# Attention and expert kernel: peak copies from another queue, a new order on GpSimd, batches written out

## The chip, the cores and the metric

The kernel runs on one core of one Trainium2 chip. The metric is the time on the device in microseconds. The core's engines are named as in the profile: PE (matrix multiplication), DVE (vector), ACT (scalar), POOL (GpSimd) and SP (which here issues DMAs only). Each engine works through its own instructions in the order in which they are written and waits on semaphores for the others.

## The reference, cut to what matters

For 32 batches of 256 tokens of width 128 it computes a modulated layer norm, an attention with 16 heads of width 8 and a causal mask, a gated residual, a second modulated layer norm, and a mixture of 8 experts with the two best of each token.

```
h = layernorm(x) * (1 + ca) + sa
logits = q·k * scale + incidence(read_lines, write_lines) * decay ** distance * bias_scale
attn = softmax(causal(logits)); x = x + ga * (attn·v @ w_out.T + b_out)
h = layernorm(x) * (1 + cb) + sb
top_vals, top_idx = top_k(h @ Wg, 2)
x = x + gb * sum over the two experts of softmax(top_vals) * (silu(h W1[e]) * (h W2[e])) W3[e]
```

The "lines" are six exterior products of two projections of width 4 per head, divided by their norm.

## The kernel before, in words

There are three stages, `setup`, `attend` and `experts`; the change touches `attend` alone.

`attend` is a software pipeline over the batches. On every engine a function `body(b, par)` holds what that engine does in iteration `b`, in 8 slots `p`; slot p is the pair of heads 2p and 2p+1 of batch `b`. Beside the heads of batch b, an iteration works ahead for later batches and behind for earlier ones: the first norm of b+4, keys, queries and lines of b+3, the split of lines of b+2, the row maxima ("prescores") of b+1, the residual and second norm of b-1 and b-2, the routing of b-2 and b-3. So iterations run from -4 to 35. `iterations` (line 98) writes out -4 to 3 and 28 to 35, and holds 4 to 27 in a hardware loop of 12 turns with two iterations each; there the value that a wait compares with is worked out in a register.

For a pair of heads the steps are: PE computes scores (L632 to L634), DVE adds the bias (L795), ACT takes the exponential (L1039), PE multiplies by the values (L661). The scores' buffer is single, so PE's scores of the next pair wait for the exponential.

A row's maximum must be taken off before the exponential. It comes from a first pass of scores (PE, L645 to L647; DVE's reduction, L807 and L812). POOL's `split_peaks` (L1176 to L1183) writes each maximum as three bf16 parts, PE turns them (job "max0" or "max1", L706), ACT copies them out negated (`peakT`, L1011), and SP's `load_peaks` (L587) copies them into three rows of the query matrix. Half 0 holds heads 0 to 7 and is prepared in the iteration before; half 1 holds heads 8 to 15 and is prepared in slots 0 to 3 of the batch itself. PE's `scores` waits for the copy in slots 0 and 4.

Keys, queries and lines are also split into three bf16 parts (high, middle, low) on ACT and POOL: `dim_part` (L1082, L1095, with remainders on POOL at L1146 and L1153) and `line_part` (L1067, L1072, with remainders at L1132 and L1137). SP stores the parts to HBM (`store_dims`, `store_lines`, L555) and reads them back as the rows of the matrices (`load_rows`, L580 to L582), half by half.

POOL also computes the lines (`crosses`, L1223 to L1234, and `line_values`, L1241 to L1251, from a root that ACT prepares at L1092), the decay of the lines (`decayed`, L1259), the inverse deviations of both norms (`inverse_std`, L1161 to L1167), and the scatter of routed tokens (L1210, four per batch, each an indirect DMA). ACT's `normalise` (L1105) uses the inverse deviation.

POOL's order within an iteration: slot 0 decay, inverse deviation of b-2; slot 1 split of half 1, first remainder of the lines; slot 2 crosses; slot 3 last remainder of the lines; slot 4 count, first scatter; slot 5 split of half 0, line values, first remainder of the dims, second scatter; slot 6 inverse deviation of b+4, third scatter; slot 7 numbering, last remainder of the dims, fourth scatter.

SP's order within an iteration: row loads of half 1 for b+1, peaks of half 1 for b, line stores for b+2, peaks of half 0 for b+1, row loads of half 0 for b+2, dims stores for b+3.

## Time and profile before

| | |
|---|---|
| median of 3 runs | 1283.97 us (1281.44 to 1284.43) |
| the profiled execution | 1275.63 us, its span 1273.9 us |
| busy share of the span | PE 79%, DVE 72%, POOL 67%, ACT 57% |
| first exponential of batch 0, of batch 4, of batch 28 | 96.00, 192.28, 845.15 us |
| end of the last head's work | about 943 us; experts and the final sum follow to 1273.9 |
| granted TensorE clock, mean | 0.958 |

A batch begins, in what follows, with ACT's exponential of its first pair of heads (L1039 in slot 0). The row of a stretch tells how long each engine was busy in it; the row of a wait tells which engine stood idle, and what ended that. "issue" in a row means that the engine waited for nothing that the profile shows.

### The profile page before, as it was taken

What the parts mean: (1) busy time and instruction counts of PE and PEld (TensorE: products, weight loads), DVE (VectorE), ACT (ScalarE), POOL (GpSimd) and SP (SyncE); (2) the same over time, 40 slices, a digit from 0 to 9 for tenths busy, and PEclk for the clock granted to TensorE, in tenths of its full rate; (3) what the DMA queues carried; (4) which work ended last, traced back from release to release, by engine and by line L of the source; (5) the groups of instructions that cost most, each with busy time, mean ns of one, the idle gap of its engine ahead of it and who ended that gap; (6) DMA issues with size and microseconds to landing.
All of it is one profiled execution on the core that took longest, in us unless ns stands there. A gap on an engine that the chain in (4) does not pass through costs nothing. (4 is left out here: it accounts for less than half of the span.)

```text
span 1273.9 us, 33824 instructions
## 1 busy us (share of the span) xinstructions
PE 1008.0 (79%) x9409; PEld 783.4 (61%) x9410; DVE 914.6 (72%) x2382; ACT 730.2 (57%) x1612; POOL 848.4 (67%) x1493
## 2 busy tenths in 40 slices
PE   2358898888888888888888888888760988888867
PEld 1246676666666666666666666667640777777653
DVE  6028898888988888887888988888844455555436
ACT  3436776766667677676766667666442444444430
POOL 7566678887778787787877878786332455555540
PEclk9999999999999999999999999999975999999988
DMA  9156555555446555555545456555213222222229
GB/s 282 31 149 182 142 142 157 153 146 147 130 132 169 141 145 140 137 149 150 157 131 149 128 139 170 141 137 159 75 35 128 65 74 73 73 74 73 69 81 353
DMA packets 205989, 169.09 MB, mean 133 GB/s; under 512 B 56944, under 2 KB 183408, under 8 KB 205808
## 3 DMA queue, kind: packets, MB, share of 16 engines
q1 hardware_dynamic: 194400, 143.21, 41.4%
q0 software_dynamic: 8704, 18.04, 4.7%
q10 hardware_dynamic: 2832, 7.20, 1.5%
q8 instruction: 25, 0.41, 0.1%
q14 instruction: 28, 0.23, 0.1%
HBM read 90.81 MB, written 76.78 MB: 132 GB/s over the span
## 5 line engine op out<-in xcount | busy, mean ns | idle before, releaser
L807 DVE TENSOR_REDUCE peak<-pre 128x6 f32<-128x768 f32 x256 | 243.2, 950 | 85.3 <-PE pre L647 83.4
L1039 ACT ACTIVATE PT<-sc 128x768 f32<-128x768 f32 x256 | 206.8, 808 | 152.2 <-DVE sc L795 148.8
L1528 POOL DMA_INDIRECT yab<-y_out,xt x136 | 130.2, 957 | 135.9 <-DVE y_out L1474 89.3
L632 PE MATMUL sc<-queries,KT 128*128 128x256 bf16 x512 | 142.3, 278 | 92.0 <-ACT PT L1039 43.9
L795 DVE TENSOR_TENSOR sc<-sc,tt 128x512 f32<-128x512 f32 x256 | 177.8, 694 | 36.9 <-PE sc L634 30.7
L828 DVE TENSOR_TENSOR tt<-inc,decay 128x512 f32<-128x512 f32 x256 | 173.8, 679 | 0.3 <-PE inc L621 0.3
L1210 POOL DMA_INDIRECT xg<-stage,slot_i x128 | 134.0, 1047 | 58.2 <-issue 38.1
L647 PE MATMUL pre<-causal,identb 128*128 128x256 bf16 x512 | 144.4, 282 | 0.0
L646 PE MATMUL pre<-KT,queries 120*128 120x256 bf16 x512 | 143.2, 280 | 0.0
L634 PE MATMUL sc<-identb,causal 128*128 128x256 bf16 x512 | 140.7, 275 | 0.0
L632 PEld LDWEIGHTS sc<-queries,KT 128*128 128x128 bf16 x512 | 50.0, 98 | 140.4 <-ACT PT L1039 75.2
L645 PE MATMUL pre<-KT,queries 120*128 120x128 bf16 x512 | 116.0, 226 | 16.4 <-DMA QI<-kq_rows 10.3
L1438 ACT ACTIVATE silu<-up 128x256 f32<-128x256 f32 x136 | 52.5, 386 | 107.4 <-PE up L1374 82.4
L1481 DVE TENSOR_TENSOR hid<-silu,up 128x256 f32<-128x256 f32 x136 | 57.1, 420 | 77.7 <-ACT silu L1438 41.7
L633 PE MATMUL sc<-queries,KT 128*128 128x128 bf16 x512 | 112.8, 220 | 0.0
L621 PE MATMUL inc<-QI,KT 128*128 128x128 bf16 x1024 | 100.8, 222 | 0.0
L1223 POOL TENSOR_TENSOR outer<-lines 128x256 f32<-128x256 f32 x128 | 88.9, 726 | 7.5 <-ACT lines L1003 7.5
L1390 PE MATMUL y<-w,hidT 128*128 x544 | 85.6, 280 | 8.4 <-ACT hidT L1448 6.4
L661 PE MATMUL pv<-PT,VP 128*32 128x256 f32 x1024 | 88.1, 408 | 1.2 <-ACT PT L1039 1.2
L621 PEld LDWEIGHTS inc<-QI,KT 128*128 128x128 bf16 x1024 | 79.8, 99 | 3.2
L1390 PEld LDWEIGHTS y<-w,hidT 128*128 128x128 f32 x544 | 71.7, 192 | 12.6 <-issue 12.5
L1474 DVE TENSOR_SCALAR y_out<-y,xt 128x128 f32<-128x128 f32 x136 | 47.0, 345 | 44.3 <-PE y L1390 30.5
(263 smaller groups left out, 2819.6 us busy)
## 6 DMA issues: line engine op xcount, KB each, us to landing
KT<-kq_rows SPq DMA_DIRECT2D x64, 480.0 KB
queries<-kq_rows SPq DMA_DIRECT2D x64, 336.0 KB
kq_rows<-dim_part SPq DMA_DIRECT2D x64, 192.0 KB, 2.2
kq_rows<-line_part SPq DMA_DIRECT2D x64, 144.0 KB
QI<-kq_rows SPq DMA_DIRECT2D x64, 144.0 KB
xt<-xg SPq DMA_DIRECT2D x136, 65.0 KB
kq_rows<-dim_part SPq DMA_DIRECT2D x64, 128.0 KB, 2.2
kq_rows<-line_part SPq DMA_DIRECT2D x64, 96.0 KB
```

What stands on the lines that cost most here:

```text
L621: last = nc.tensor.matmul(inc[:, n, t, :], KT[par][:, h, blk], QI[par][:, h, blk], start=True, stop=True)
L632: nc.tensor.matmul(sc[:, n, 0:T], KT[par][:, h, 0:P], QF[par][:, h, :], start=True, stop=False)
L634: last = nc.tensor.matmul(diagonal(sc, n), causal[:], identb[:].unsqueeze(1).broadcast_to([P, 2, P]), start=False, stop=True)
L646: nc.tensor.matmul(pre[:, n, P:3 * P], QF[par][0:TOP, h, P:T], KT[par][0:TOP, h, :], start=False, stop=False)
L647: last = nc.tensor.matmul(diagonal(pre, n), identb[:], causal[:].unsqueeze(1).broadcast_to([P, 2, P]), start=False, stop=True)
L795: nc.vector.tensor_tensor(diag, diag, tt[p % 2][:], ALU.add).then_inc(added.sem, 1)
L807: nc.vector.reduce_max(peak[half][:, i:i + 2, 0:3], pre[:, :, 0:3 * P].rearrange("p n (g k) -> p n g k", g=3), AX.X)\
L828: nc.vector.tensor_tensor(tt[p % 2][:], inc[:], decay[:, 2 * p:2 * p + 2, :].unsqueeze(2).broadcast_to([P, 2, NT, P]), ALU.mult).then_inc( ...
L1039: nc.scalar.activation(PT[p % 4][:], sc[:, :, 0:3 * P], ACT.Exp).then_inc(exped.sem, 1)
L1210: nc.gpsimd.indirect_dma_start(xg[0:E * CAP, :], bass.IndirectOffsetOnAxis(slot_i[:, t, k:k + 1], 0), stage[par][:, t, k, :], None).then_i ...
L1390: last = nc.tensor.matmul(y[r % 2][:, 0:D], hidT[r % 2][:, m * P:(m + 1) * P], w3[:, span(e, 1), m, :].rearrange("p e d -> p (e d)"), star ...
L1528: nc.gpsimd.indirect_dma_start(yab, bass.IndirectOffsetOnAxis(xt[r][:, D:D + 1].bitcast(i32), 0), y_out[r % 8][:], None).then_inc(y_sent[r ...
```

## The change

It moves the issue of the peak copies from SP to ACT: after its copy of the maxima ACT waits for that copy to end and issues the DMA. SP's body is then row loads of half 1 for b+1, dims stores for b+2, line stores for b+2, row loads of half 0 for b+2.

It changes the order on POOL: slot 0 decay; slot 1 split of half 1, last remainder of the dims (of b+2, before it was at the end of the iteration before), inverse deviation of b-2, first remainder of the lines; slots 2 and 3 as before; slot 4 count, first scatter; slot 5 split of half 0, second scatter, line values; slot 6 third scatter, inverse deviation of b+4, first remainder of the dims, fourth scatter; slot 7 numbering.

On ACT the normalisation of b-2 moves from slot 1 to slot 2, behind the middle part of the lines, and the middle part of the dims from slot 6 to slot 7.

In the iterations below 0 (`filling`) DVE does the crosses, line values, decay and remainders in place of POOL, and ACT takes the middle part of the lines in slot 1.

All 40 iterations are written out, and no wait compares with a register. The helpers `crosses`, `line_values`, `decayed` and the remainders move, unchanged in what they compute, to where both engines can call them.

```diff
 def iterations(engine, body):
-    for b in range(-4, 4):
-        body(b, b % 2)
-    with engine.Fori(2, NB // 2 - 2) as i:
-        body(i * 2, 0)
-        body(i * 2 + 1, 1)
-    for b in range(NB - 4, NB + 4):
+    for b in range(-4, NB + 4):
         body(b, b % 2)
...
+        def line_remainder(eng, ops, jb):
+            wait(eng, line_high, jb)
+            ops.tensor_tensor(line_rest[:], line_val[:], line_part[:, 0, :], ALU.subtract).then_inc(line_rested.sem, 1)
...
+        def dim_last(eng, ops, jb):
+            wait(eng, dim_mid, jb)
+            ops.tensor_tensor(dim_part[:, 2], dim_rest[:], dim_part[:, 1], ALU.subtract).then_inc(dim_low.sem, 1)
+        def filling(b):
+            return isinstance(b, int) and b < 0
...
-                def load_peaks(jb, par, half):
-                    hold(used[f"max{half}"], jb)
-                    sp.dma_start(QF[par][TOP:TOP + 3, 8 * half:8 * half + 8, :], peakT[half][:]).then_inc(peak_loaded[half].sem, 16)
                 def body(b, par):
                     if live(b + 1):
                         load_rows(b + 1, 1 - par, 1)
-                    if live(b):
-                        load_peaks(b, par, 1)
                     if live(b + 2):
+                        store_dims(b + 2, par)
                         store_lines(b + 2, par)
-                    if live(b + 1):
-                        load_peaks(b + 1, 1 - par, 0)
-                    if live(b + 2):
                         load_rows(b + 2, par, 0)
-                    if live(b + 3):
-                        store_dims(b + 3, 1 - par)
...
+                def fill(b, p):
+                    if p == 0 and live(b + 2):
+                        decayed(dve, nc.vector, b + 2)
+                        dim_last(dve, nc.vector, b + 2)
+                    if p == 1 and live(b + 2):
+                        line_remainder(dve, nc.vector, b + 2)
+                        line_last(dve, nc.vector, b + 2)
+                    if p == 3 and live(b + 3):
+                        crosses(dve, nc.vector, b + 3)
+                    if p == 5 and live(b + 3):
+                        line_values(dve, nc.vector, b + 3)
+                        dim_remainder(dve, nc.vector, b + 3)
...
                         nc.scalar.activation(peakT[half][:], B[0:24, 0:T], ACT.Copy, scale=-1.0).then_inc(done, 1)
+                        wait(act, used[name], jb)
+                        settle(act, act_settled)
+                        act.dma_start(QF[par][TOP:TOP + 3, 8 * half:8 * half + 8, :], peakT[half][:])\
+                           .then_inc(peak_loaded[half].sem, 16)
...
+                        if p == 1 and filling(b) and live(b + 2):
+                            line_second(b + 2)
...
-                        if p == 1 and live(b - 2):
+                        if p == 2 and live(b + 2) and not filling(b):
+                            line_second(b + 2)
+                        if p == 2 and live(b - 2):
                             normalise(b - 2, shift2, rs2, nb2, xhat2, ready["norm2"], normed2)
...
-                        if p == 6 and live(b + 3):
+                        if p == 7 and live(b + 3):
                             wait(act, dim_rested, b + 3)
                             nc.scalar.activation(dim_part[:, 1], dim_rest[:], ACT.Copy).then_inc(dim_mid.sem, 1)
...
+                        if p == 0 and live(b + 2) and not filling(b):
+                            decayed(pool, nc.gpsimd, b + 2)
                         if p == 1 and live(b):
                             split_peaks(b, 1)
+                        if p == 1 and live(b + 2) and not filling(b):
+                            dim_last(pool, nc.gpsimd, b + 2)
+                        if p == 1 and live(b - 2):
+                            inverse_std(b - 2, var2, mv2, ve2, nm2, norm_step2, rs2, rstd2, nb2, shift2, normed2)
+                        if p == 1 and live(b + 2) and not filling(b):
+                            line_remainder(pool, nc.gpsimd, b + 2)
...
                         if p == 4 and live(b - 3):
                             count_run(b - 3)
                             scatter_ready(b - 3)
+                            scatter(b - 3, 1 - par, 0)
                         if p == 5 and live(b + 1):
                             split_peaks(b + 1, 0)
+                        if p == 5 and live(b - 3):
+                            scatter(b - 3, 1 - par, 1)
+                        if p == 5 and live(b + 3) and not filling(b):
+                            line_values(pool, nc.gpsimd, b + 3)
+                        if p == 6 and live(b - 3):
+                            scatter(b - 3, 1 - par, 2)
                         if p == 6 and live(b + 4):
                             inverse_std(b + 4, var, mv1, ve1, nm1, norm_step, rs1, rstd, nb1, shift, normed)
+                        if p == 6 and live(b + 3) and not filling(b):
+                            dim_remainder(pool, nc.gpsimd, b + 3)
+                        if p == 6 and live(b - 3):
+                            scatter(b - 3, 1 - par, 3)
```

## Rows read from the trace of the kernel before

**Rows 1.** Windows, batches 4-27: us, busy PE, PEld, DVE, ACT, POOL; PEclk, DMA, GB/s
```profile
192.28:845.15 652.87, 559.48 (x5980) 432.06 (x5979) 554.41 (x1393) 447.51 (x890) 523.77 (x985) 0.98 0.53 145
```

**Rows 2.** Windows, batches 3, 12, 13, 14 and 28, same columns
```profile
167.62:192.28 24.66, 22.68 (x254) 18.09 (x252) 22.43 (x59) 18.46 (x37) 18.61 (x38) 1.00 0.60 158
...
409.61:438.17 28.56, 23.65 (x250) 18.11 (x249) 23.24 (x59) 18.68 (x37) 21.59 (x42) 0.94 0.50 134
...
438.17:464.49 26.32, 23.10 (x253) 17.95 (x253) 22.83 (x59) 18.65 (x39) 22.05 (x42) 1.00 0.56 154
...
464.49:491.65 27.16, 22.48 (x250) 17.47 (x249) 23.22 (x59) 18.58 (x38) 21.59 (x42) 1.00 0.52 141
...
845.15:872.52 27.37, 23.62 (x248) 18.31 (x247) 22.19 (x55) 17.87 (x36) 21.55 (x40) 0.94 0.54 141
```

**Rows 3.** Waits in batches 4 to 27: us in total, times, longest
```profile
PE sc L632 <- DMA queries<-peakT: 34.8, 24, 2.2
...
ACT line_part L1067 <- POOL line_val L1259: 36.2, 24, 1.7
...
POOL newton L1241 <- ACT newton L1092: 37.4, 24, 1.9
...
POOL peak_part L1176 <- DVE peak L812: 19.7, 12, 2.2
```

**Rows 4.** Timeline, batch 12, half 1: start us, us, instruction [idle before <-releaser]
```profile
411.00 0.17 DVE L812 TENSOR_REDUCE peak<-peak 128x8 f32<-128x16 f32 x1
...
414.63 0.20 POOL L1176 CAST peak_part<-peak 128x16 bf16<-128x16 f32 x1
...
417.34 0.76 SPq L587 DMA_DIRECT2D queries<-peakT  x1
...
422.41 0.37 PE L632 MATMUL sc<-queries,KT 128*128 128x256 bf16 x1 [2.21 <-DMA queries<-peakT]
```

**Rows 5.** Timeline, batch 30, half 1: issue of the copy and scores
```profile
904.47 0.72 SPq L587 DMA_DIRECT2D queries<-peakT  x1
...
906.82 0.27 PE L632 MATMUL sc<-queries,KT 128*128 128x256 bf16 x1 [0.91 <-DMA queries<-peakT]
```

**Rows 6.** Timeline, ACT in batch 3
```profile
171.61 0.87 ACT L1105 ACTIVATE xhat<-x_all,nb,rs 128x128 f32<-128x128 f32 x2
...
174.17 0.81 ACT L1039 ACTIVATE PT<-sc 128x768 f32<-128x768 f32 x1 [1.69 <-DVE sc L795]
...
177.03 0.81 ACT L1039 ACTIVATE PT<-sc 128x768 f32<-128x768 f32 x1 [0.69 <-DVE sc L795]
...
183.17 0.81 ACT L1039 ACTIVATE PT<-sc 128x768 f32<-128x768 f32 x1 [0.26 <-DVE sc L795]
...
184.44 0.26 ACT L1092 ACTIVATE newton<-root 128x64 f32<-128x64 f32 x1
...
186.98 0.36 ACT L1011 ACTIVATE peakT<-bank 24x256 bf16<-24x256 f32 x1
...
188.50 0.63 ACT L1095 ACTIVATE dim_part<-dim_rest 128x512 bf16<-128x512 f32 x1 [1.16 <-POOL dim_rest L1146]
```

**Rows 7.** Instructions of line 587: ns min/median/max
```profile
L587 SPq DMA_DIRECT2D queries<-peakT x64: 698/748/941, 91.4 to 926.3; - x64
```

**Rows 8.** Timeline, POOL in batch 11: first and last step of the run
```profile
401.83 0.32 POOL L1241 TENSOR_TENSOR newton<-newton,norm_half 128x64 f32<-128x64 f32 x1 [1.21 <-ACT newton L1092]
...
408.20 0.20 POOL L1167 TENSOR_TENSOR nb<-nm,rs 128x2 f32<-128x2 f32 x1
```

**Rows 9.** Groups of the page: line, instruction xcount | busy us, mean ns | idle
```profile
L795 DVE TENSOR_TENSOR sc<-sc,tt 128x512 f32<-128x512 f32 x256 | 177.8, 694 | 36.9 <-PE sc L634 30.7
...
L1223 POOL TENSOR_TENSOR outer<-lines 128x256 f32<-128x256 f32 x128 | 88.9, 726 | 7.5 <-ACT lines L1003 7.5
```

**Rows 10.** Instructions of line 898: ns min/median/max
```profile
L898 DVE TENSOR_TENSOR stage<-stage,egap x32: 161/163/1489, 179.2 to 963.3; 128x2 f32<-128x2 f32 x32
```

**Rows 11.** DMA queue: packets, MB, share of 16 engines
```profile
q14 instruction: 28, 0.23, 0.1%
```

More of the change, by code:

```diff
@@ L521, in attend, with slots, crosses @@
             .rearrange("p k (t x) -> p k t x", t=NT)[:, :, :, 0:2 * triple]
+        def slots(par, kq, rows):
+            if rows == "raw":
+                return kq_rows[par][kq, RAW0:TOP].rearrange("(s r) h t -> (r h) s t", s=NS)
+            main = kq_rows[par][kq, 0:RAW0].rearrange("(s r) h t -> r h s t", s=NS)
+            main = main[0:DH] if rows == "dims" else main[DH:NM]
+            return main.rearrange("r h s t -> (r h) s t")
+        def crosses(eng, ops, jb):
+            wait(eng, used["lines"], jb)
+            wait(eng, crossed, jb - 1)
+            settle(eng, crosses_settled)
+            for n in range(2):
+                p1 = lines[:, n].rearrange("p t (i h) -> p t i h", h=H)
+                p2 = lines[:, 2 + n].rearrange("p t (j h) -> p t j h", h=H)
+                for t in range(NT):
+                    last = ops.tensor_tensor(
+                        outer[:, NT * n + t].rearrange("p (i j) h -> p i j h", i=PD),
+                        p1[:, t].unsqueeze(2).broadcast_to([P, PD, PD, H]), p2[:, t].unsqueeze(1).broadcast_to([P, PD, PD, H]),
+                        ALU.mult)
+            last.then_inc(outered.sem, 1)
+            wait(eng, outered, jb)
+            wait(eng, squares, jb - 1)
+            wait(eng, line_turn, jb - 1)
+            by_kind = outer[:].rearrange("p (k t) f h -> p k t f h", k=2)
+            ops.tensor_tensor(cross_first, by_kind[:, :, :, 1:4, :], by_kind[:, :, :, 4:13:4, :], ALU.subtract)
+            for r, (f0, f1) in enumerate(((11, 14), (13, 7), (6, 9))):
+                last = ops.tensor_tensor(cross_last[:, :, :, r, :], by_kind[:, :, :, f0, :], by_kind[:, :, :, f1, :], ALU.subtract)
+            last.then_inc(crossed.sem, 1)
@@ L555, in spread @@
                         sp.dma_start(dst[:, s0:s0 + count], src).then_inc(done, 16)
-                def store_dims(jb, par):
-                    hold(dim_low, jb)
-                    for kq in range(2):
-                        spread(slots(par, kq, "dims"), dim_part[:, :, kq], kq, dims_stored.sem)
                 def store_lines(jb, par):
@@ L569, in store_lines, with store_dims @@
                         spread(slots(par, kq, "decayed")[:, :, half], line_part[:, :, 2 * T + kq * P:2 * T + (kq + 1) * P], kq, lines_stored.sem)
+                def store_dims(jb, par):
+                    hold(dim_low, jb)
+                    for kq in range(2):
+                        spread(slots(par, kq, "dims"), dim_part[:, :, kq], kq, dims_stored.sem)
                 def load_rows(jb, par, half):
@@ L1097, in body, with line_second @@
                             normalise(b + 4, shift, rs1, nb1, xhat, ready["norm"], normed)
+                def line_second(jb):
+                    wait(act, line_rested, jb)
+                    nc.scalar.activation(line_part[:, 1, :], line_rest[:], ACT.Copy).then_inc(line_mid.sem, 1)
                 def normalise(jb, shift, rs, nb, xhat, read, done):
@@ L1256, in decayed @@
-                def decayed(jb):
-                    wait(pool, used["lineT"], jb)
-                    nc.gpsimd.tensor_tensor(
-                        line_val[:, 2 * T:3 * T].rearrange("p (n k) -> p n k", n=2),
-                        line_val[:, 0:2 * T].rearrange("p (n k) -> p n k", n=4)[:, 0:4:3, :],
-                        v["line_decay"][:], ALU.mult).then_inc(line_decayed.sem, 1)
                 pool.wait_ge(init, 1)
```

104 lines of the change are left out of this document (36 added, 68 removed).

## Prediction

> **What bounds the kernel now.** I read the windows by stage first. The stretch of batches 4 to 27 is one steady regime: 652.87 us, so 27.20 us a batch [rows 1], more than half of the span. No engine is full there (PE 86%, DVE 85%, POOL 80%, ACT 69%), so it is held by waits between engines that each run in a fixed order. I therefore read single batches next [rows 2]. Batch 3, the last before the loop, has the work of a full batch and takes 24.66 us; batch 13 takes 26.32 and batch 14 27.16 at a granted clock of 1.00, batch 12 takes 28.56 at 0.94. Batch 28 is written out and still takes 27.37 us: the loop is not what costs the 2.5 us, some engine has fallen behind.
>
> The waits say which [rows 3]: PE waits 34.8 us for the copies of the maxima (24 times, so the longer one in every batch), ACT 36.2 us for POOL's decayed lines (all 24 batches). In batch 12 the second half's maximum is ready at 411.17, but POOL begins to split it at 414.63, without idle time before it: it was finishing the batch before, then the decay and an inverse deviation. SP issues the copy at 417.34 and PE starts the scores at 422.41 after 2.21 us of idling [rows 4]. From issue to scores that is 5.07 us, behind SP's row loads in the same queue; with no loads about, in batch 30, it is 2.35 us [rows 5].
>
> POOL has little to spare. Of 27.20 us its two real waits, for the maxima and for the root, take (37.4 + 19.7) / 24 = 2.38 us [rows 3], so its own work with the small gaps between steps is 24.82 us. No order of that work gives a shorter period.
>
> **The change, part by part.** I work out a new period T for a steady batch, counted from the first exponential (ACT L1039), with batch 3 as the pattern, since there POOL was not late. Batch 3 starts at 167.62 [rows 2].
>
> *Splits first, last remainder of the dims after them.* POOL's split of half 1 comes ahead of the dims' last remainder and the inverse deviation, which are the larger part of its 3.46 us of lateness in rows 4. The decay moves up past the remainder too, so ACT's wait for it (36.2 / 24 = 1.5 us) goes. What is late next: PE's own first and second slots, which end no sooner than in batch 3 (6.55 us to the third exponential, 174.17 - 167.62 [rows 6]); I take 0.2 us off for row loads that SP, no longer held by the peaks, issues earlier: 6.35. SP's store of the dims goes out later by about that lateness, 3 us, and its line stores and half-0 loads stand behind it; those wait for POOL's last line remainder anyway, which comes later still, so it costs nothing. If that cover went, PE would wait up to 3 us for its rows.
>
> *Peaks from ACT's queue.* SP loses a 0.75 us issue [rows 7] and, what matters more, no longer holds its loads back until a maximum is out. ACT gains it twice a batch: wait for its own copy to end (0.1 us more than the overlap now), issue 0.75, hand-over 0.06, together 0.91 us. No ACT issue of this transfer is in the trace; nothing (if issuing hides) and 1.88 us (twice SP's longest, 0.94) are my bounds. I take 0.91, as the row is for the same transfer. Behind it on ACT stand, in slot 2, the second line copy, the normalisation that the change moves there (0.87, 0.80 with overlap) and the next exponential. ACT's free time in that slot was 0.69 us [rows 6], so the slot grows by 0.91 + 0.80 - 0.69 = 1.02 us, from 2.86 to 3.88. In slot 6 there is free time for it, since the second dims copy, which waited for POOL there 1.16 us, moves to slot 7.
>
> *Landing.* The copy of half 1 is now issued 7.5 us into the batch (6.35, an exponential of 0.81 and a copy of 0.36), and ACT lets the scores of slot 4 start at 11.1 (6.35 + 3.88 + 0.81 and a hand-over). It may take 3.6 us. Bounds from rows: 2.35 and 5.07. I take 2.9, near the low end, because nothing stands ahead of it in its own queue. Then it hides.
>
> *From there to the next batch.* Third to fifth exponential: 6.14 in batch 3, less 0.4 of ACT's lateness that DVE's small steps had already cost, 5.75. To the end of ACT's root and POOL's start: 184.44 + 0.26 - 183.17 + 0.08 = 1.61 [rows 6]. POOL's run from there to the deviation holds one scatter, the line values, the dims' remainder and an inverse; now the order is other, the sum the same: 408.40 - 401.83 = 6.57 [rows 8]. Then ACT's second dims copy (0.63) and normalisation (0.87), 1.42 with overlaps, stand before the next exponential. T = 6.35 + 3.88 + 5.75 + 1.61 + 6.57 + 1.42 = 25.6 us. POOL's 24.8 fits under it, barely: the peak wait is removed and a wait of ACT for POOL's dims remainder becomes the last one.
>
> *Clock.* In about every second batch of the loop PE, after long stretches of steady work, is granted 1.2 in place of 2.4 GHz for a short while (0.94 as batch 12's mean); batch 12 against batch 14 is 1.4 us for two batches [rows 2], 0.7 a batch. PE will not be the last to end in as many places, so I take 0.4, between 0 and 0.7. A batch then takes 26.0.
>
> *Sum.* 24 batches x (27.20 - 26.0) = 28.8. Batch 28 loses its lag, about 2.0. Batches 2 and 3 had no lag and get the longer slot 2: -1.5 together.
>
> *Fill.* The four batches before the first exponential run a chain of single steps; crosses, line values and remainders go from POOL to DVE, which is idle there. POOL takes 0.73 us for each of four products of 128x256; DVE's nearest row is 0.69 for twice that size [rows 9]. At half the price the products save 1.5 us in a pass and the line values and remainders, under 4 of the 6.57 us in rows 8, some 1.6; less about 1 where ACT's own copies end later than the products, that is 2 a pass and 6 for three. Against it DVE's steps come between its maxima of batch 0. I take 4.5; bounds 1 and 9.
>
> *No loop.* A register step beside a wait lies under other work. Written-out code must be fetched: one small DVE step of 32 took 1.49 us in place of 0.16, in the loop's first turn, where its code is new [rows 10]; queue 14 brings 28 packets of code in the whole run now [rows 11]. Some 44 more packets for 22 batches, stalled at that rate, cost 2 to 3 us: -3.0. Bounds 0 and 32 (a stall per batch on the path).
>
> Total 28.8 + 2.0 - 1.5 + 4.5 - 3.0 = 30.8. The profiled execution took 1275.63 us (its span 1273.9), so 1244.8; the median is 8.3 us above that run, 1284.0 - 30.8 = 1253.
>
> **Rivals.**
> 1. *Cheap issue.* ACT's issue hides and T falls to POOL's floor of 24.8, 25.2 with the clock: 24 x 2.0 + 2 = 50 less, 1234. For it: ACT is only 69% busy. Against: slot 2 is local, and POOL would need to run without any wait.
> 2. *A wait takes the place.* With an issue of 1.9 us, or POOL's root wait kept, T is 26.6 and 27.0 with the clock: 24 x 0.2 + 2 = 7 less, 1277. For it: POOL's order leaves 0.8 us of margin, and ACT now waits for POOL directly before the first exponential.
> 3. *Late landing, slower than before.* The row loads are in flight when both halves' copies go out, and SP's loads for half 0 now leave earlier, at about that time. If each copy takes 5.07 us, half 1 is 1.44 us late; half 0 is issued near 20.2 + 1.44 (slot 6, 186.98 - 183.17 after the fifth exponential, plus its copy), lands at 26.7, and the first exponential follows PE's scores and DVE's sum (0.69 [rows 9], PE about as long), some 1.46 later: T = 28.2, 28.6 with the clock, 34 us more than now: 1318. It decides from a landing of about 4.4 us, where T is 26.8. Against it: the 2.35 row.
>    The Trainium skill (page "DMA: Bandwidth & Descriptors", section "Issuing engines are not separate DMA queues") speaks for this one: transfers started by different engines end on the same 16 DMA engines and interleave, so another issuer saves issue time only. The DMA share of 0.53 in rows 1 leaves room for either reading. By that rule alone the sum would lose the whole gain of the landing and be this rival's.
> 4. *Code loading, slower.* Two stalls of 1.33 us in every batch on the path: 61 us more than my sum less the 3 counted, 1311. It cancels the gain from about 25 stalls, one a batch. Against: batch 3, written out, has 24.66.
>
> **How the numbers follow.** Forecast 1253 (1240 to 1266) with a chance of 0.50; rival 1 0.17; rival 2 0.20; rival 3 0.08; rival 4 0.05. The range 1230 to 1274 leaves out the lowest part of rival 1, the upper part of rival 2, and rivals 3 and 4, 2 in 10. About 0.3%, 3.9 us, is what a measurement of this kernel can tell from none. Faster by more: 0.50 + 0.17 + most of rival 2, 0.84; within it 0.05; slower 0.11.
>
> **What would show it.** Right: the period falls to 25.3 to 26.3; POOL starts the split of half 1 within 0.5 us of the maximum; PE's wait for the peaks is mostly gone; ACT waits for POOL's dims remainder in slot 7, and slot 2 is nearly 4 us. The first exponential comes at 91 to 92 instead of 96. Wrong: a wait of PE for the copies at 5 us from issue (rival 3), stretched small steps beside code packets (rival 4), or slot 2 no longer than now (rival 1).

## The result, and the profile after

The changed kernel takes 1314.58 us (median of 10 runs, 1303.05 to 1327.14), the kernel before, run beside it, 1282.08 (10 runs, 1279.70 to 1285.71): 1.0236 of the time before, interval 1.0195 to 1.0276. It is slower by 2.4%, where 1253 us, faster by 2.4%, was forecast. All ratios here are taken over the runs within 1.5% of a kernel's fastest, so they are not quite the quotients of the medians. The profiled execution took 1322.97 us (span 1321.2), 8.4 above the median, and is read against the 1275.63 of before, which is 6.5 below its own.

Windows of the changed kernel by stage (columns as in [rows 1]): to the first exponential, batches 0 to 3, batches 4 to 27, and the rest.

```profile
0.00:95.64 95.64, 37.59 (x152) 27.17 (x154) 52.89 (x140) 32.31 (x58) 28.70 (x66) 1.00 0.62 171
95.64:202.96 107.32, 88.48 (x945) 70.00 (x947) 83.66 (x184) 67.82 (x131) 70.00 (x136) 0.95 0.50 132
202.96:880.15 677.19, 568.22 (x5980) 439.53 (x5973) 552.42 (x1393) 442.89 (x889) 521.95 (x985) 0.96 0.54 141
880.15:1321.20 441.05, 334.14 (x2346) 261.99 (x2338) 245.96 (x718) 183.29 (x536) 194.83 (x257) 0.89 0.34 100
```

Batches 4 to 27 take 677.19 us against 652.87 [rows 1], 28.22 against 27.20 a batch. Of the 47.3 us between the two profiled executions 24.3 lie there, 11.0 in batches 0 to 3 (96.28 before, from the table of times) and 12.3 behind batch 28 (428.75 before); the first exponential comes 0.4 us earlier, not 4.5. Some 15 of the 47.3 us come from the choice of the executions, since the medians differ by 32.5.

One batch, split into its 8 slots at the starts of ACT's exponentials, tells where. The mean length of each slot over batches 4 to 27, in us, for both kernels and for those experiments that the argument needs most:

| kernel | 0 | 1 | 2 | 3 | 4 | 5 | 6 | 7 | batch |
|---|---|---|---|---|---|---|---|---|---|
| before | 4.28 | 2.42 | 2.78 | 4.27 | 4.08 | 2.63 | 3.42 | 3.33 | 27.20 |
| changed | 3.60 | 3.60 | 3.85 | 2.71 | 3.41 | 2.64 | 2.94 | 5.46 | 28.22 |
| e9_few_rows | 2.84 | 3.46 | 3.85 | 2.87 | 3.35 | 2.64 | 2.94 | 4.29 | 26.25 |
| e1_held | 2.62 | 5.26 | 3.89 | 2.90 | 3.30 | 2.64 | 2.94 | 3.92 | 27.46 |
| e2_sp_peaks | 2.61 | 4.52 | 2.92 | 4.43 | 3.16 | 2.68 | 3.00 | 3.88 | 27.19 |
| e8_apart_held | 2.62 | 4.58 | 3.85 | 4.58 | 4.46 | 2.64 | 2.94 | 3.91 | 29.58 |
| e10_sp0 | 2.61 | 4.62 | 3.85 | 3.19 | 3.18 | 2.64 | 2.94 | 3.90 | 26.94 |
| e15_half1_at_exp | 2.62 | 4.31 | 3.87 | 3.03 | 3.32 | 2.64 | 2.94 | 3.94 | 26.67 |

Half 1 did what was forecast: slots 3 and 4 together lose 2.23 us (6.12 against 8.35), slot 2 gains 1.07. The loss is at the border of the batches: slot 7 gains 2.13 us, and slot 0, though shorter than before, stays 1.0 us above the 2.62 of e1. Waits of PE in the changed kernel, batches 4 to 27 (us in total, times, longest), which answer to [rows 3]:

```profile
PE sc L692 <- DMA queries<-peakT: 45.3, 14, 7.7
PE sc L692 <- ACT PT L1119: 24.6, 55, 0.8
...
PE pre L705 <- DMA QI<-kq_rows: 3.9, 7, 1.1
```

Before, PE waited 24 times, for half 1's copy. Now it waits for half 0's, in 13 of 24 batches for 2.0 to 7.7 us (the fourteenth wait is 0.2 us long). Timeline of the changed kernel around half 0's copy for batch 15 (start, us, instruction, idle before and its releaser):

```profile
512.19 0.33 SPq L651 DMA_DIRECT2D KT<-kq_rows  x1
...
513.90 0.74 ACTq L1090 DMA_DIRECT2D queries<-peakT  x1
514.52 0.70 SPq L651 DMA_DIRECT2D KT<-kq_rows  x1
...
519.49 0.27 PE L692 MATMUL sc<-queries,KT 128*128 128x256 bf16 x1 [3.22 <-DMA queries<-peakT]
```

(L651 is a row load, L1090 a copy of maxima, L692 the first matrix multiplication of the scores.) SP issues half 0's row loads 1.71 us ahead of the copy (each L651 opens 960 KB: 480 of keys, 336 and 144 of queries), half 1's 0.62 us behind it, and PE starts the scores 5.59 us after the copy's issue. For batch 16, the same view:

```profile
542.90 0.74 ACTq L1090 DMA_DIRECT2D queries<-peakT  x1
...
545.27 0.27 PE L692 MATMUL sc<-queries,KT 128*128 128x256 bf16 x1
545.33 0.33 SPq L651 DMA_DIRECT2D KT<-kq_rows  x1
```

Here the loads go out 2.43 us behind the copy, and PE starts without a wait. The pattern holds over all 24 copies of this stretch, for batches 5 to 28. In the 13 late ones half 0's loads begin between 1.88 us ahead of the copy's issue and 0.59 us behind it, and PE starts 4.3 to 9.8 us after the issue. In the other 11 they begin 0.75 to 2.68 us behind, and PE starts 2.3 to 2.6 us after it.

The packets show where the time goes. The copy is 27 packets, 12,300 bytes in all. In those on time the first packet starts 1.39 to 1.40 us after the issue, and the last ends 1.65 to 1.76 us after it. In the late ones the first starts only 2.70 to 6.67 us after the issue, and the last ends 0.4 to 2.3 us later. So the copy mostly waits before its first packet, while the loads pass. The windows from the issue to the first packet, for batches 15 and 16 (the last two columns are the busy share of the DMA engines and GB/s):

```profile
513.90:517.10 3.20, 2.36 (x25) 2.05 (x22) 2.98 (x10) 1.68 (x3) 2.82 (x6) 1.00 0.89 232
542.90:544.29 1.39, 1.39 (x18) 1.35 (x16) 1.29 (x7) 0.10 (x1) 1.24 (x2) 1.00 0.06 8
```

Before the change SP itself issued the copy, and its row loads of half 0 stood behind it in its queue: the copy always went first. And half 1's loads followed those of half 0 by 9 us (at 5.4 us into the batch, behind the dims stores), where now they follow by about 2.

Half 1's copy for batch 16, where the loads are far away:

```profile
548.71 0.17 DVE L874 TENSOR_REDUCE peak<-peak 128x8 f32<-128x16 f32 x1
...
549.58 0.27 POOL L1264 CAST peak_part<-peak 128x16 bf16<-128x16 f32 x1
...
556.46 0.74 ACTq L1090 DMA_DIRECT2D queries<-peakT  x1
...
559.98 0.28 PE L692 MATMUL sc<-queries,KT 128*128 128x256 bf16 x1 [0.61 <-ACT PT L1119]
```

POOL begins 0.70 us after the maximum is done (3.46 in [rows 4]), and the last to release PE is ACT's exponential, not the copy.

### The profile page after: what moved, and what is told of

Same layout as the page of the kernel before. It is cut to its first block and busy times, and to the rows that moved or that the text cites. A ratio compares the mean times of both kernels' runs of the same rounds, so it can differ in the third digit from the quotient of the medians.

```text
span 1321.2 us, 31575 instructions
## 1 busy us (share of the span) xinstructions
PE 1028.4 (78%) x9409; PEld 798.7 (60%) x9410; DVE 934.9 (71%) x2432; ACT 726.3 (55%) x1612; POOL 815.5 (62%) x1443
## 5 line engine op out<-in xcount | busy, mean ns | idle before, releaser
L692 PE MATMUL sc<-queries,KT 128*128 128x256 bf16 x512 | 144.7, 283 | 106.5 <-DMA queries<-peakT 61.1
L694 PE MATMUL sc<-identb,causal 128*128 128x256 bf16 x512 | 143.6, 280 | 0.0
L692 PEld LDWEIGHTS sc<-queries,KT 128*128 128x128 bf16 x512 | 50.8, 99 | 150.1 <-ACT PT L1119 77.1
L1264 POOL CAST peak_part<-peak 128x16 bf16<-128x16 f32 x64 | 13.4, 210 | 147.0 <-DVE peak L874 146.8
L721 PE MATMUL pv<-PT,VP 128*32 128x256 f32 x1024 | 90.9, 420 | 0.7 <-ACT PT L1119 0.7
L536 POOL TENSOR_TENSOR outer<-lines 128x256 f32<-128x256 f32 x116 | 80.7, 729 | 0.0
```

What stands on the lines that cost most here:

```text
L692: nc.tensor.matmul(sc[:, n, 0:T], KT[par][:, h, 0:P], QF[par][:, h, :], start=True, stop=False)
L694: last = nc.tensor.matmul(diagonal(sc, n), causal[:], identb[:].unsqueeze(1).broadcast_to([P, 2, P]), start=False, stop=True)
```

## The experiments

Theory: half 0's copy is late because the change lets the row loads out beside it. Rivals: the written-out code stalls; the clock is a cause of its own; the new order on POOL and ACT costs the time; the copy is slow because ACT issues it.

### e9_few_rows: half 0's loads taken away

```diff
-                    sp.dma_start(KT[par][0:TOP, heads, :], kq_rows[par][0, :, heads, :]).then_inc(done, 16)
...
+                    few = half == 0 and jb >= 2
+                    n = 1 if few else TOP
+                    sp.dma_start(KT[par][0:n, heads, :], kq_rows[par][0, 0:n, heads, :]).then_inc(done, 16)
...
```

> The changed kernel with the row loads of half 0 cut from 960 KB to one row of each of the three matrices from batch 2 on (half 0 is then computed from old rows, so this part of the computation is left out). Theory (half 0's copy is late because the row loads of half 0, followed 2 us later by those of half 1, share the DMA engines with it): without them the copy lands 1.7 us after its issue unless half 1's loads meet it, PE's wait for the copies in batches 4 to 27 falls from 45 us to under 15, and a batch takes 25.5 to 26.3 us, the period that the prediction had. Rival (the copy is late because it is issued by ACT, whatever SP does, or the time is in the code or the clock): 27.5 to 28.5 us a batch.

1254.49 us, 0.9717 of before (0.9694 to 0.974). Windows of this kernel, batches 14 and 15:

```profile
461.84:487.78 25.94, 22.99 (x249) 17.73 (x249) 23.05 (x58) 18.31 (x38) 21.67 (x42) 1.00 0.51 139
487.78:513.37 25.59, 22.82 (x249) 17.79 (x249) 22.80 (x59) 18.20 (x38) 21.78 (x42) 1.00 0.39 106
```

From batch 13 on the period alternates between 25.6 and 25.9 us; the batches of 25.9 are those with one long step on DVE, which the point *No loop* below explains. In batches 5 to 11 every second copy was still late, by up to 2.5 us, when half 1's loads met it (9.2 us in six waits over all 24 batches). So the period of the forecast exists in this kernel, code and order on the engines included. What stands between is half 0's row loads, by either of two costs: the copy that they hold up, or the rows that PE waits for (e1).

### e14_few_rows1: half 1's loads taken away

```diff
-                    few = half == 0 and jb >= 2
+                    few = half == 1 and jb >= 2
```

> The changed kernel with the row loads of half 1 cut to one row of each of the three matrices from batch 2 on, those of half 0 kept (half 1 is then computed from old rows, so this part of the computation is left out). Theory (any 960 KB of loads beside the copy make it late): half 0's loads still go out near the copy and it is late in many batches, by 2 to 4 us where it is: 26.5 to 27.8 us a batch. Rival (only the 1.9 MB of both halves together do): 25.6 to 26.2 us a batch, as with half 0's cut.

1305.75 us, 1.0139 of before (1.0098 to 1.0181); 27.60 us a batch. PE's waits, batches 4 to 27:

```profile
PE sc L696 <- DMA queries<-peakT: 38.2, 13, 3.9
```

Half 0's 960 KB alone make the copy late by 2.3 to 3.9 us in 12 batches (the thirteenth wait is 0.2 us long). The longest wait falls from 7.7 to 3.9 us, the sum only from 45.3 to 38.2.

### e1_held: the copy first

```diff
                         store_lines(b + 2, par)
+                        if live(b + 1):
+                            hold(peak_loaded[0], b + 1)
                         load_rows(b + 2, par, 0)
```

> The changed kernel with one wait more on SP: the row loads of half 0 go out only when the copy of half 0's maxima has landed. Theory (the change lost the order copy before loads, and the copy now shares the DMA engines with 960 KB of loads): half 0's copy lands about 1.7 us after its issue in every batch, PE's wait for it (61 us) falls below 15, the stretch of batches 4 to 27 goes from 28.2 to 25.6 to 26.4 us a batch, the whole to about 1262 (1245 to 1275). Rival code (stalls where written-out code is fetched cost the time): unchanged, 1305 to 1320. Rival clock (PE's lowered clock is a cause of its own): the stretches at 0.5 stay at 24 and the time above 1295.

1300.30 us, 1.0092 of before (1.005 to 1.0134), not the 1262 that was expected. The wait for the copy is gone, and most of the expected gain went into a new wait. PE's waits, batches 4 to 27:

```profile
PE pre L707 <- DMA QI<-kq_rows: 36.2, 24, 3.3
```

Slots 7 and 0 fall to 3.92 and 2.62 us, as on time, and slot 1 grows from 3.60 to 5.26: the rows now go out 2.55 us ahead of the batch, followed 2 us later by half 1's, and PE wants them in slot 1. The first exponential is where the prediction had it. Timeline of ACT:

```profile
91.10 0.81 ACT L1121 ACTIVATE PT<-sc 128x768 f32<-128x768 f32 x1 [0.35 <-DVE sc L857]
```

The time fits the clock's rival (above 1295), but its other sign does not: in batches 4 to 27 the clock is at its lower level for 17 us in all, where the changed kernel has 58, and the granted mean is 0.99 in place of 0.96. What costs the time here is the wait for the rows.

### e2_sp_peaks and e5_act_only: the parts of the change apart

In e2 both copies go back to SP at their old places, with everything else as changed; in e5 only the copies move to ACT in the kernel before.

```diff
-                        wait(act, used[name], jb)
-                        settle(act, act_settled)
-                        act.dma_start(QF[par][TOP:TOP + 3, ...], peakT[half][:]).then_inc(...)
...
+                    if live(b + 1):
+                        load_peaks(b + 1, 1 - par, 0)
```

> The changed kernel with the copies of the maxima issued by SP again, at their old places in its order; POOL's new order, DVE's fill and the written-out batches stay. Theory: half 0's copy again goes ahead of its loads and is never late, half 1's lands near 5 us behind loads but is issued earlier than before since POOL splits at once; no issue on ACT. 26.2 to 27.0 us a batch, 1262 to 1285. Rival code: 1300 to 1320, as the code is as long. Rival POOL and ACT order (the new order of POOL, or the normalisation in slot 2, costs the time): above 1300.

> The kernel before with the one change that ACT issues the copies; loop, order on POOL, ACT and SP, and the fill stay. Theory: SP lets half 0's loads out beside half 0's copy here too, so it lands late in many batches, while half 1's loads, still behind the dims stores, meet half 1's copy: slower than before by 10 to 50 us, 1295 to 1335. Rival (the copies on ACT are a gain, and the order on POOL or the written-out code costs the time): 1250 to 1280.

e2: 1295.34 us, 1.0054 of before (1.0018 to 1.0089), 27.19 us a batch. e5: 1335.19 us, 1.0377 (1.0326 to 1.0428), 28.33 us a batch, PE's waits in batches 4 to 27:

```profile
PE sc L622 <- DMA queries<-peakT: 59.6, 22, 3.9
```

Copies on ACT with nothing else lose 3.8%; that is the whole loss and more. Half 0's copy is late there in all 24 batches, by 2.1 to 4.0 us (in a few of them the profile names no releaser, so the row has 22).

The rest of the change, in e2, neither loses nor gains in sum over the steady batches; its 0.5% lies outside them, and the time is above the 1285 of its theory and below the 1300 of its rivals. Within a batch slot 0 falls from 4.28 to 2.61 us, since ACT no longer waits for the decayed lines, and slot 1 grows from 2.42 to 4.52, where PE waits for the rows (20.6 us in 23 waits). Before, the one wait had covered the other. But e2 is no clean complement of e5, since it has a wait that neither kernel has: SP's dims stores now stand behind half 1's copy, and ACT waits for them in slot 3 (4.43 us long). ACT's row in e2, batches 4 to 27:

```profile
ACT dim_part L1169 <- DMA kq_rows<-dim_part: 39.3, 24, 3.4
```

The wait is 1.6 us a batch, so e2 does not show what the rest of the change is worth without it; e10 below comes nearer.

### e3_written_out and e4_loop: the code

e3 is the kernel before with all iterations written out; e4 is the changed kernel with the loop.

```diff
-    for b in range(-4, NB + 4):
+    for b in range(-4, 4):
         body(b, b % 2)
+    with engine.Fori(2, NB // 2 - 2) as i:
...
```

> The kernel before with all iterations written out and nothing else. Theory: some 20 to 30 small steps of DVE stretched to about 1.5 us beside code packets, of which a part lies on the path: 4 to 12 us slower, 1286 to 1294. Rival code: 25 to 40 us slower, 1307 to 1322.

> The changed kernel with the hardware loop of before over batches 4 to 27. Theory: late copies of half 0 stay, PE's wait for them about 60 us; only the code stalls go: 1302 to 1312. Rival code: 1275 to 1285.

e3: 1294.02 us, 1.0025 of before (0.9983 to 1.0068), that is 3 us more, between 2 less and 9 more: no difference is shown. e4: 1336.67 us, 1.0278 (1.0204 to 1.0352): taking the code away helps nothing. PE's waits in e4, batches 4 to 27:

```profile
PE sc L697 <- DMA queries<-peakT: 65.9, 17, 4.8
```

e4 has more of these waits than the changed kernel. Half 0's loads begin 0.7 us ahead of the copy's issue there in the median, and 0.6 us behind it in the changed kernel; why they come earlier with the loop is not shown. (The border between late and on time is not the same in every kernel: in e4 six batches with loads 0.40 to 0.45 us behind the copy have no wait.) Code loading as the main cause is out.

### e6_apart, e8_apart_held, e7_apart_sp0, e11_spread: half 1's loads moved

e6 exchanges the dims stores and half 1's loads in SP's order, which puts the loads 7.4 us into the batch; e8 adds the wait of e1, e7 puts half 0's copy on SP. e11 keeps SP's order of the changed kernel, has half 0's copy on SP, and holds half 1's loads until half 0's rows have landed.

```diff
 def body(b, par):
+    if live(b + 2):
+        store_dims(b + 2, par)
     if live(b + 1):
         load_rows(b + 1, 1 - par, 1)
     if live(b + 2):
-        store_dims(b + 2, par)
         store_lines(b + 2, par)
```

> The changed kernel with one exchange in SP's order: the dims stores of b+2, which wait for POOL in slot 1, come ahead of the row loads of half 1 for b+1, so that these no longer follow the loads of half 0 within 2 us, as they did not before the change either (there 9 us apart). The copies stay on ACT. Theory that only half 0's loads make the copy late: little changes, 27.5 to 28.2 us a batch. Theory that both halves' loads together do: the copy comes earlier, PE's wait for it halves, 26.3 to 27.2 us a batch, 1275 to 1295.

> The same exchange, and the row loads of half 0 held on SP until the copy of half 0 has landed. Theory (two transfers at the batch's border, the copy and the rows, each late when the other goes first, and the rows late because half 1's loads share the engines with them): the copy lands in 1.7 us, half 0's 960 KB alone land before slot 1 wants them, PE's wait for rows falls from 36 us to under 10, 25.6 to 26.4 us a batch, 1250 to 1270. Rival (960 KB alone take too long after the landing): 26.8 to 27.2 us a batch, as with the hold alone.

> The same exchange, with half 0's copy issued by SP just ahead of half 0's loads, as before the change, and half 1's by ACT. Theory: as with the hold, but the loads need not wait for the landing: 25.6 to 26.2 us a batch, 1248 to 1268, the best of these. Rival (SP's issue is as late as the hold, or the copy is slow behind stores in SP's queue): 26.6 to 27.2.

> The same, and the row loads of half 1 held on SP until those of half 0 have landed, so that they go out near 1.5 us into the batch, between both copies. Theory: the rows of half 0 land alone, PE's wait for rows falls from about 0.9 to 0.3 us a batch, and half 1's loads end before half 1's copy goes out at 7.5 us: 25.6 to 26.0 us a batch, 1250 to 1268. Rival (half 1's loads, later, meet half 1's copy as they did when they went out at 7.4 us): slots 3 and 4 grow to 4 us and more, 28 us a batch.

None gained. In the order of the texts above: e6 1323.64 us (1.0278 of before, 1.0208 to 1.0349), e8 1366.72 (1.0596, 1.0569 to 1.0622), e7 1316.91 (1.0182, 1.0105 to 1.026) and e11 1324.13 (1.0294, 1.0224 to 1.0364). e6 with 28.03 us a batch falls in the range of its first theory, but the copies of both halves wait there, which that theory did not have; e11 with 28.08 came out as its rival said; e8 with 29.58 and e7 with 28.05 lie outside what was expected. The reason is the same mechanism on the other half. Timeline of e8, half 1's copy:

```profile
626.38 0.34 SPq L651 DMA_DIRECT2D KT<-kq_rows  x1
...
627.27 0.74 ACTq L1093 DMA_DIRECT2D queries<-peakT  x1
633.18 0.37 PE L695 MATMUL sc<-queries,KT 128*128 128x256 bf16 x1 [2.99 <-DMA queries<-peakT]
```

Half 1's loads now leave 0.89 us ahead of half 1's copy, and it takes 5.91 us from issue to scores: slots 3 and 4 grow to 4.58 and 4.46 us. In e11 the rows of half 0 take until 4.1 us into the batch, half 1's loads follow there, up to 3.6 us ahead of half 1's copy, and this copy is again the one that waits. PE's waits in e11, batches 4 to 27:

```profile
PE sc L701 <- DMA queries<-peakT: 51.6, 26, 2.6
```

### e13_half1_held: half 0's loads left free

```diff
                     if live(b + 1):
+                        if live(b):
+                            hold(peak_loaded[0], b)
                         load_rows(b + 1, 1 - par, 1)
```

> The changed kernel with both copies on ACT and one wait more on SP: the row loads of half 1, not those of half 0, are held until half 0's copy has landed. Theory (half 0's loads, free to go as early as 9 us ahead of the batch, then end before or near the copy, and half 1's no longer lie beside it): the copy lands within 3 us of its issue, no wait of PE for rows, 25.6 to 26.8 us a batch, 1255 to 1285. Rival (half 0's 960 KB alone, out at 8 to 5 us ahead, make the copy as late as now): 27.5 to 28.5 us a batch, 1305 and above.

1316.27 us, 1.0143 of before (1.0092 to 1.0194), 28.05 us a batch, 44.0 us in 15 waits for the copies: the rival. Half 0's loads alone suffice, as in e14.

### e16_keys_first: the same queue, the other order

Half 0's copy is on SP as in e10 below, but the keys' 480 KB go out ahead of it.

```diff
                     sp.dma_start(KT[par][0:TOP, heads, :], kq_rows[par][0, :, heads, :]).then_inc(done, 16)
+                    if half == 0 and live(jb - 1):
+                        load_peaks(jb - 1, 1 - par, 0)
                     sp.dma_start(QF[par][0:RAW0, heads, :], ...)
```

> Half 0's copy on SP, half 1's on ACT, and one exchange in SP's order: the first of half 0's three row loads (the keys, 480 KB) goes out ahead of half 0's copy, the other two (480 KB) behind it, where SP now stands waiting for the maxima some 2 us a batch. Theory (the rows' lateness is the only thing left): half 0's rows land about 2 us earlier, PE's wait for them (0.9 us a batch) goes, slot 1 falls from 4.6 to about 3.5 us, the copy is at most 0.5 us later: 25.6 to 26.3 us a batch, 1248 to 1270. Rival (the copy behind 480 KB in the queue is late again): slots 7 and 0 grow, 27 us or more.

1359.27 us, 1.0598 of before (1.0557 to 1.064): the copy is late in all 24 batches. Timeline of e16:

```profile
614.69 0.33 SPq L656 DMA_DIRECT2D KT<-kq_rows  x1
615.14 0.75 SPq L645 DMA_DIRECT2D queries<-peakT  x1
...
620.02 0.27 PE L701 MATMUL sc<-queries,KT 128*128 128x256 bf16 x1 [5.06 <-DMA queries<-peakT]
```

0.45 us behind a load of 480 KB the copy takes 4.88 us to the scores, on SP as on ACT. The issuer made no difference here; what was under way when the copy went out did. Not all of the loss is this: SP's waits for the stores, which belong to the keys' load, now stand ahead of the copy too, and it is issued 2.65 us after ACT's copy of the maxima ends (612.49).

### e10_sp0, e12_sp0_loop, e15_half1_at_exp: part of the gain

e10: half 0's copy on SP just ahead of half 0's loads, half 1's on ACT, SP's order otherwise as changed. e12: the same with the loop. e15: e10 with half 1's loads held until the batch's first exponential.

```diff
                     if live(b + 1):
+                        hold(exped, b, 1)
                         load_rows(b + 1, 1 - par, 1)
```

> The changed kernel with half 0's copy back on SP, just ahead of half 0's row loads in the same queue; half 1's copy stays on ACT, SP's order otherwise as changed. Theory (half 0's copy only needs to go ahead of the loads, half 1's gains from ACT): no wait of PE for the copies; rows of half 0 about 1 us late in slot 1, as with both copies on SP (0.9 us a batch there); slots 2 and 3 as in the changed kernel: 2.6 + 4.4 + 3.85 + 2.7 + 3.2 + 2.6 + 2.9 + 3.9 = 26.2 us a batch, 1255 to 1275. Rival (DMA traffic moves the loss wherever the copies stand): 27 us a batch or more, 1285 and above.

> Half 0's copy on SP, half 1's on ACT, SP's order as changed, and the hardware loop of before in place of the written-out batches. Theory (with no copy late, the code stalls are what the loop saves: about 20 stretched steps of DVE of up to 1.4 us, half of them on the path): 5 to 12 us faster than the same written out. Rival (register steps beside waits cost more than code fetch): slower by 5 us or more.

> Half 0's copy on SP, half 1's on ACT, and half 1's row loads held until the batch's first exponential, 3 us later than now and 3 us earlier than where they met half 1's copy. Theory: half 0's rows land a little earlier, slot 1 falls from 4.6 to about 4.1 us, half 1's copy at 7.5 us finds the loads near their end: 26.4 to 27.0 us a batch, 1268 to 1285. Rival (loads still under way at half 1's copy): slots 3 and 4 grow, 27.5 us a batch or more, above 1290.

e10: 1280.28 us, 0.9946 of before (0.9917 to 0.9975), short of the 1255 to 1275 expected; of the 0.7 us a batch that it misses 0.5 lie in slot 3, where DVE's long steps are (*No loop* below). e12: 1282.35, 0.9961 (0.9935 to 0.9987), not the 5 to 12 us faster that the theory expected of the loop: the two do not differ by more than their runs. e15: 1266.91 us, 0.9871 (0.9836 to 0.9905), 1.3% ahead of the kernel before and the fastest that leaves no part of the computation out. PE's waits in e15, batches 4 to 27:

```profile
PE sc L701 <- ACT PT L1129: 25.7, 63, 0.9
PE pre L714 <- DMA QI<-kq_rows: 15.0, 18, 2.0
```

Half 1's loads leave 1.2 us into the batch, behind half 0's rows and 6 to 8 us ahead of half 1's copy: the copies hardly wait (1.6 us in 3 waits over the 24 batches), and the rows' wait is 15.0 us, where e10 has 23.0. The 26.67 us a batch are still above 25.6, mostly in slot 1 (4.31 against 3.46 in e9).

## Why the prediction was wrong, point by point

*What bounds the kernel now.* The two waits that were named did go: PE no longer waits for half 1's copy, and ACT no longer waits for the decayed lines. What was missed is that the row loads lay close behind both (e2). The pattern for the new period, batch 3, was not a full batch: POOL is busy for 18.61 us with 38 steps there, 21.6 to 22.1 with 42 in the others [rows 2], as four of its steps fall outside the window. That 25.6 came out all the same (e9) is in part luck.

*Splits first.* Right: POOL splits half 1 0.2 to 0.7 us behind the maximum in batches 4 to 27, and the first two slots take 6.11 us where the copy is on time (batch 21), forecast 6.35. But this step took 0.2 us off "for row loads that SP, no longer held by the peaks, issues earlier". **This is the step that failed.** That hold was what kept the loads behind the copy; to release it was booked as a gain of 0.2 us a batch, and it cost 2.0 to 7.7 us in 13 of 24 batches: 28.22 us a batch, not 26.0. The same step put SP's later store of the dims at nothing, and named what would follow if its cover went: "PE would wait up to 3 us for its rows". That is what e1 shows, 36.2 us in 24 waits of up to 3.3 us, and what e2 (20.6 us) and e10 (23.0) keep.

*Peaks from ACT's queue.* Right to 0.03 us: slot 2 is 3.85 us long, forecast 3.88. The parts add up as the sum had them: from 2.78 before, the copy alone makes 3.07 (e5) and the normalisation alone 2.92 (e2), each mostly within ACT's free 0.69 us, which both together use up once. ACT's issues (line 1090) have a median of 0.743 us, SP's had 0.748 [rows 7].

*Landing.* For half 1 better than taken: its packets end 1.66 us after the issue, where 2.9 was allowed to the scores. The reason given, that nothing stands ahead of it in its own queue, did not do it: nothing stands ahead of it in ACT's queue in e8 either, and there it takes 5.91 us. What did it is that half 1's loads now leave 12 us ahead of half 1's copy in the median (2.5 before), which the prediction did not count on; e8 and e11 show it late with loads close ahead. For half 0 the sum had no term at all; it stood in rival 3 only. The row that spoke against that rival, 2.35 us [rows 5], is from batch 30, where no loads go out any more: it could not speak about a copy beside loads.

*From there to the next batch.* Right where no copy is late: T was 25.6, batch 21 takes 25.54, and e9 takes 25.6 or 25.9. ACT's wait for POOL's remainder of the dims became the wait before the next batch, as the sum had it. Waits of ACT in the changed kernel, batches 4 to 27:

```profile
ACT dim_part L1176 <- POOL dim_rest L590: 27.9, 24, 1.6
```

*Clock.* Wrong in direction: 0.4 us a batch was set aside in place of the 0.7 of before, and the mean granted over these batches fell from 0.98 [rows 1] to 0.96. It goes with the waits: e1 has 0.99, e9 0.99, e10 1.00 with no wait for a copy of that length. The prediction put the lower level, 1.2 GHz, behind "long stretches of steady work"; it missed the wait that comes directly before. In batches 4 to 27 of the changed kernel every stretch at 0.50 begins during a wait of PE for a late copy or within 0.9 us of its end, and 12 of the 13 long waits have one. After the wait that ends at 519.49 (batch 15):

```profile
519.75:523.16 3.41, 3.41 (x32) 2.05 (x29) 1.29 (x2) 1.41 (x2) 0.17 (x1) 0.50 0.62 161
```

Before the change the lower stretch of batch 12 begins at 421.89, in PE's wait for half 1's copy [rows 4].

*Fill.* Right as a mechanism (91.10 in e1, 91.54 in e10, forecast 91 to 92) and swallowed by the first late copy: issued at 88.60, it lets PE begin at 93.62, after 2.28 us of idling, and the first exponential comes at 95.64.

*No loop.* The packets are right: 43 more on queue 14 (71; 28 in [rows 11]), forecast 44. The price is not shown, since the interval of e3's 3 us includes zero; that it met the 3.0 forecast is luck. And the reading of [rows 10] that gave the price is wrong. The step of 1.49 us stood beside POOL's last remainder of the lines and ended with it. Before the change, batch 5:

```profile
231.74 1.64 POOL L1137 TENSOR_TENSOR line_part<-line_rest,line_part 96x768 bf16<-96x768 f32 x1
...
231.91 1.49 DVE L898 TENSOR_TENSOR stage<-stage,egap 128x2 f32<-128x2 f32 x1
```

The same in e12, whose batches 4 to 27 are a loop, in batch 18; no code packet moved beside such a step in those batches of e12:

```profile
588.50 1.64 POOL L590 TENSOR_TENSOR line_part<-line_rest,line_part 96x768 bf16<-96x768 f32 x1
588.53 1.65 DVE L972 TENSOR_TENSOR slot_pick<-hot,slot_at 128x32 f32<-128x32 f32 x1
```

Over the 18 kernels of this case, batches 4 to 27 hold 235 DVE steps of a kind that otherwise takes under 0.25 us and that took over 1 us. Every one ends within 0.06 us of the end of this POOL step, and packets of code moved beside only 24 of them. They depend on when DVE reaches its small steps, not on the loop: 9 of them in the changed kernel and 14 in e4 with the loop, 20 in e10 and 18 in e12 with the loop, 1 before and 2 in e3 written out. In the changed kernel slot 3 takes 3.27 us in the batches with such a step and 2.38 in the others, slots 2 to 4 together 0.5 us more. So the sum's term for code has no run that shows it, and the new order brought a cost that the sum did not have. Rows of the changed kernel's page and of the tile of one small step, which answer to [rows 10] and [rows 11]:

```profile
q14 instruction: 71, 0.58, 0.2%
```

```profile
L959 DVE TENSOR_TENSOR slot_pick<-hot,slot_at x32: 177/222/1576, 187.1 to 999.3; 128x32 f32<-128x32 f32 x32
```

*The rivals.* Rival 3 named the mechanism and nearly the time (1318; 1314.58), at a chance of 0.08. That its time is so near is luck: it had both halves late by 1.4 us and more in every batch, and the run has half 1 on time and half 0 late in 13 of 24, by up to 7.7. Rival 4 is excluded by e3 and e4; its time took the 3 us counted for code off twice (1253 + 61 is 1314, not 1311), and its sign, stretched small steps, is there by another cause. Rival 1 is excluded by slot 2, rival 2 by e9. The page that the prediction cited for rival 3, the Trainium skill, "DMA: Bandwidth & Descriptors", section "Issuing engines are not separate DMA queues", says that transfers meet on the same 16 engines whoever starts them, and that another issuer saves only issue time. The traces of e5 and e16 agree: in e5 ACT's issue saves PE no wait for the copies (59.6 us; 34.8 before [rows 3]) and in e16 SP's copy beside SP's own loads waits as well (93.3 us).

*Still open.* Behind the last batch the kernels do the same work, and their profiled executions differ there by granted clock: from the start of batch 31 to the end 353.67 us at 0.90 before, 363.31 at 0.88 changed, 368.87 at 0.87 in e10, 354.83 at 0.91 in e15. Why is not settled, so the argument above goes by the stretch of batches 4 to 27. Nor is it shown why a small copy's first packet waits while loads pass: no run took the steps between issue and first packet apart.

## What to carry to other kernels

A wait that looks like lost time in a queue may be what keeps a small urgent transfer ahead of large ones. Before it is removed, list for each transfer what will be in flight when it is issued, and take its landing time from a row with the same neighbours, not from a quiet stretch. When a wait is taken away, look for the next transfer due in the same slot: here the copy was due for slot 0 and the rows for slot 1, and of the kernels that compute everything only those with the copy ahead of half 0's rows in one queue gained (e10, e12), and most with half 1's rows held to lie between the two copies (e15).

## What was not expected of the hardware

- A copy of 12 KB in 27 packets ends about 1.66 us after its issue when it goes out alone; its first packet starts after 1.39. With row loads issued from 1.9 us before to 0.6 us after it, the first packet starts after 2.7 to 6.7 us and the reader 4.3 to 9.8 us after the issue (changed kernel). It was so on the loads' queue (e16, 4.88 us) and on another engine's queue alike.
- A small DVE step of 0.16 to 0.2 us that starts with POOL's 1.64 us step on `line_part`, or up to 0.7 us behind its start, can last until that step ends: 235 times in 18 kernels, each time to within 0.06 us. Not every one does: 88 others ended inside it in under 0.3 us. What the two share is not shown.
- In the changed kernel the granted clock of PE falls to its lower level (0.50) at the end of waits of 2 us and more: 12 of 13 in batches 4 to 27.
- 960 KB of row loads take longer to land than the gap left for them: in e11 SP saw half 0's rows complete near 4.1 us into the batch, 7.9 us after the first of them was issued.
- When the same 960 KB leave matters more than on whose queue the copies are: half 1's loads at 1.2, 4.1 and 7.4 us into the batch give 26.67, 28.08 and 28.05 us a batch (e15, e11, e7).
